# A staging place that changes home earlier, pair sums behind a tile's keys, and the keys' exponential taken from a relu

### Which function is being tuned?

```python
q = elu(x @ Wq.T) + 1;  k = elu(x @ Wk.T) + 1;  v = x @ Wv.T      # 16 heads of 64
KV = einsum('bshd,bshe->bhde', k, v)
out = einsum('bshd,bhde->bshe', q, KV) / (einsum('bshd,bhd->bsh', q, k.sum(1)) + 1e-6)
x = layernorm(x + out @ Wo.T)
h = silu(x @ (wg/127).T) * (x @ (wu/127).T)
x = layernorm(x + h @ (wd/127).T)
```

### What does the change do?

Three things. `NWB_C` goes from 18 to 15 and the pairs' slots come a little closer together (46/20 groups apart for 47/20); the stores of finished blocks get a lag of 5 for 4, and the transposes of the first two query chunks are issued in tile 5, those of the next two at the start of tile 6, where all four stood. VectorE's pair sums of a tile's second and third key slots are done after the fourth key group. ScalarE makes the keys' exponential in two passes, relu(-x) into a float32 buffer and then exp(-relu(-x)), and VectorE drops the minimum for keys. The buffer lies where the first x chunk of the output stage is loaded, so that load comes after the last key's exponential.

```diff
-NWB_C = 18
+NWB_C = 15
-PAIR_AT = tuple(1 + (47 * k) // 20 for k in range(24))
+PAIR_AT = tuple(1 + (46 * k) // 20 for k in range(24))
...
+        relu_k = at("relu_k", 201, [128, D], F32)
         x_f32 = at("x_f32", 201, [128, 2, D], F32)
...
                 elif c == 0:
-                    e.wait_ge(*xt_cast(NT - 1, 3))
+                    e.wait_ge(act_exp, kq_no["K", NT - 1, CPT - 1] + 1)
...
-                for g in {6: (0, 1, 2, 3)}.get(t, ()):
-                    transpose_q(g)
-                    load_q(g + CPT)
+                if t == 6:
+                    for g in (2, 3):
+                        transpose_q(g)
+                        load_q(g + CPT)
                 for n in range(12 if t <= TPS else 8):
                     k = pair_at(t, n, 1)
                     if k is not None and k + 2 < NBLK:
...
+                    if t == TPS + 1 and n == 5:
+                        for g in (0, 1):
+                            transpose_q(g)
+                            load_q(g + CPT)
-                    if t == NT - 1 and n == 0:
+                    if t == NT - 1 and n == 4:
                         load_x(0)
...
                 e.wait_ge(act_exp, n + 1)
-                if kind != "H":
+                if kind == "Q":
                     e.tensor_scalar_min(te, te, 1.0).then_inc(dve_min, 1)
-                    e.wait_ge(dve_min, n + 1 - 4 * CPT)
+                    e.wait_ge(dve_min, CPT * t + i + 1)
                 e.scalar_tensor_tensor(out, ps[p][:, cols], 0.0, te,
                                        ALU.max, ALU.add).then_inc(pair_free[p], 1)
...
                     k_fin(t, c)
-                    pair_sums(pair_at(t, c, 2))
+                    for n in {0: (0,), 3: (1, 2, 3)}.get(c, ()):
+                        pair_sums(pair_at(t, n, 2))
...
+                elif kind == "K":
+                    e.wait_ge(act_exp, n)
+                    e.activation(relu_k[:], ps[p][:], AF.Relu, scale=-1.0).then_inc(act_relu, 1)
+                    e.wait_ge(act_relu, 4 * CPT + CPT * (t - 2) + i + 1)
+                    e.activation(texp[:, n % 3, :], relu_k[:], AF.Exp, scale=-1.0
+                                 ).then_inc(act_exp, 1)
                 else:
                     e.activation(texp[:, n % 3, :], ps[p][:], AF.Exp).then_inc(act_exp, 1)
...
             def pair_casts(t, n):
-                k = pair_at(t, n, 4)
+                k = pair_at(t, n, 5)
```

### What did one profiled run look like?

One profiled execution on the slowest core, in us unless ns is written; L12 is line 12 of the kernel. 1 busy time (PEld: TensorE's weight loads), 2 busy tenths in 40 slices (PEclk: granted clock), 3 DMA queues, 4 the chain that ended last, 5 costly groups with the idle time before them and its releaser, 6 DMA issues.

```text
span 1429.1 us, 21333 instructions; the slowest of 8 cores (1422.0 to 1429.1 us)
## 1 busy us (share of the span) xinstructions
PE 1381.6 (97%) x6434; PEld 630.5 (44%) x6564; DVE 1053.4 (74%) x1402; ACT 478.9 (34%) x725; POOL 572.1 (40%) x442
## 2 busy tenths in 40 slices
PE   6999989869999999999999999999999999999998
PEld 2444434434444444444444444444444444444443
DVE  2756887767778989766789886768998675777533
ACT  4425546433335554000454500035551002455200
POOL 3716764655017677100555520035553002444200
PEclk9999999989999999999999999999999999999999
DMA  9977998665796885793575357445543742444111
GB/s 295 323 241 230 301 299 272 218 192 170 222 303 198 281 249 185 218 220 97 168 234 161 135 162 193 143 152 165 170 167 129 192 133 104 173 154 152 48 68 67
DMA packets 133648, 270.89 MB, mean 190 GB/s; under 512 B 74912, under 2 KB 74912, under 8 KB 133408
## 3 DMA queue, kind: packets, MB, share of 16 engines
q1 hardware_dynamic: 125472, 239.11, 54.7%
q10 hardware_dynamic: 8064, 30.41, 6.0%
HBM read 195.04 MB, written 57.67 MB: 177 GB/s over the span
## 4 chain that ended last, share of the span: by engine, by line
PE 92%; DMA 3%; DVE 2%; issue 1%; ACT 0%; SPq 0%; ACTq 0%; POOL 0%; DVEq 0%; POOLq 0%
PE ps L706 39%; PE ps L740 22%; PE ps L631 19%; PE ps L697 8%; PE ps L760 2%; DMA q_fm<-q_ld 1%; PE ps L658 1%; PE ps L794 1%; DMA w_stage<-wk 1%; PE ps L751 1%; DMA wst<-wgi 1%; PE ps L681 0%; DMA out<-outb 0%; DVE texp L904 0%; ACT texp L1267 0%
## 5 line engine op out<-in xcount | busy, mean ns | idle before, releaser
L706 PE MATMUL ps<-ln1T,ring_a 128*128 128x512 bf16 x992 | 239.0, 380 | 1.7
L1349 ACT ACTIVATE snap_g<-ps 128x512 f32<-128x512 f32 x144 | 85.8, 597 | 409.7 <-PE ps L706 407.3
L1520 POOL TENSOR_TENSOR stats<-stats,consts 128x1 f32<-128x1 f32 x64 | 36.3, 568 | 438.7 <-DVE stats L982 429.6
L706 PE MATMUL ps<-ln_sum,ring_a 128*128 128x512 bf16 x762 | 186.5, 379 | 3.1 <-ACT snap_g L1349 0.9
L740 PE MATMUL ps<-wd_sb,h_a 128*128 128x512 bf16 x731 | 164.8, 379 | 0.7
L740 PE MATMUL ps<-wd_sb,h_b 128*128 128x512 bf16 x727 | 164.6, 380 | 0.9
L706 PEld LDWEIGHTS ps<-ln1T,ring_a 128*128 128x128 bf16 x1024 | 100.0, 98 | 121.0 <-issue 1.3
L706 PE MATMUL ps<-ln1T,ring_b 128*128 128x512 bf16 x512 | 121.0, 380 | 0.0
L706 PEld LDWEIGHTS ps<-ln_sum,ring_a 128*128 128x128 bf16 x768 | 73.7, 98 | 97.5 <-issue 12.6
L1511 POOL TENSOR_TENSOR snap_g<-snap_g 128x512 f32<-128x512 f32 x48 | 60.8, 1267 | 138.7 <-ACT snap_g L1349 138.7
L1349 ACT ACTIVATE snap_u<-ps 128x512 f32<-128x512 f32 x144 | 83.6, 597 | 96.7 <-PE ps L706 50.3
(11 more groups left out here) (131 smaller groups left out, 2124.6 us busy)
## 6 DMA issues: line engine op xcount, KB each, us to landing
ring_a<-scr_gu SPq DMA_DIRECT2D x64, 896.0 KB, 5.2
ring_b<-scr_gu SPq DMA_DIRECT2D x32, 896.0 KB, 4.9
x_f<-x SPq DMA_DIRECT2D x32, 512.0 KB, 4.7
out<-outb SPq DMA_DIRECT2D x31, 512.0 KB, 2.9
wst<-wgi SPq DMA_DIRECT2D x24, 512.0 KB, 7.7
wst_w<-wdi SPq DMA_DIRECT2D x24, 512.0 KB, 7.2
xt_stage<-xt SPq DMA_DIRECT2D x18, 512.0 KB, 10.7
scr_q<-q_stage ACTq DMA_DIRECT2D x32, 256.0 KB, 6.0
```

The source lines that it names most:

```text
L706: mm = e.matmul(out, ring(n)[:, W_PART[i], j * 128:(j + 1) * 128], ln_operand(i, j), start=(j == 0 and not add), stop=(j == 3), skip_group ...
L1349: e.activation(snaps(b)[:, i, :], bank, AF.Copy).then_inc(act_snap, 1)
L1520: e.tensor_tensor(st[:, 15:16], st[:, 14:15], consts[:, 1:2], ALU.pow).then_inc(pool_rstd, 1)
```

### How fast was the old version?

| | |
|---|---|
| median of 3 runs (range) | 1433.76 us (1433.17 to 1434.41) |
| the profiled execution's own time | 1430.68 us |
| its span on the slowest core (all cores) | 1429.1 us (1422.0 to 1429.1) |
| TensorE busy | 1381.6 us, 97% |
| VectorE busy | 1053.4 us, 74% |
| ScalarE busy | 478.9 us, 34% |
| GpSimd busy | 572.1 us, 40% |
| 200 to 250 us: TensorE busy, granted clock | 46.19 of 50 us, 0.97 |
| 250 to 300 us | 45.70 of 50 us, 0.93 |
| 300 to 350 us | 38.74 of 50 us, 0.86 |

### What was predicted before the run?

TensorE was taken to bound the kernel: waits of 11.1 + 7.6 us and three slowed starts of 1.85 us make 24 us, less some 4 us of new short waits, 20 us gained: 1413 us, between 1406 and 1425.

### What happened to the run time?

The edit hardly moved the run time (-0.49%).

| | before | after |
|---|---|---|
| median of 15 runs each, one after the other | 1435.4 us | 1429.31 us |
| ratio to before, 95% interval | | 0.9951 [0.994, 0.9962] |
| profiled execution's own time | 1430.68 us | 1426.12 us |
| its spans, lowest to highest core | 1422.0 to 1429.1 us | 1411.6 to 1424.6 us |
| mean of the eight spans | 1425.6 us | 1418.9 us |

The ratio leaves out runs that a lower clock of a whole die disturbed. The kernel is faster by 0.49%, some 7 us; 20 us were forecast, and the measured time lies above the forecast range of 1406 to 1425.

The account below looks back on a forecast made before the run.

Parts of the forecast that it names:

- VectorE's waits: Value projections on TensorE waiting for VectorE to finish keys and free their PSUM pair: two waits, 7.6 us together, gone.
- the largest gap: TensorE's wait before the key-value product for ScalarE's copy of the values: 11.1 us, to be removed.
- it splits them in twos, so loads pass between: Query transposes into the third place's first home, issued two at a time so that weight loads get through between.
- ScalarE's second pass: About 1.03 us more in each of 24 key groups; ScalarE nearly full, but not beyond it.
- strongest other side: ScalarE nearly full frees keys' PSUM late in six tiles: about 30 us lost, 1440 us; chance of slower 0.06.
- Slowed starts: TensorE's 16 matmuls after each of three waits take 5.30 us against 3.45; 1.85 us each to be gained.
- New short waits: New waits expected on ScalarE or on a weight load, keeping some 4 us of the gain.
- a weight load behind two transposes: One named place, besides ScalarE, for new waits that together keep some 4 us.

Follow-up runs that it names:

- the staging part alone: Kernel before with third place moved at pair 15, closer pair slots, later stores, transposes in twos; minimum and pair sums as before: 1428.35 us, ratio 0.997.
- the keys' part alone: Changed kernel with pair slots, store lag, the third place's move and all four transposes put back as before: 1427.8 us, ratio 0.9951.

### Why was the prediction right in sign and wrong in size?

The main cause of the outcome: of two gains forecast, the one from VectorE's waits came, and the largest gap stayed on the slowest core. The kernel gained 0.49% (ratio 0.9951), and the keys' part with the pair sums' new place, run without any of the staging part, gained the same 0.49% (1427.8 us). The staging part was to remove the largest gap, 7.8 to 11.1 us by core in tile 6; after the change that gap was still 3.9 to 11.5 us, because two transposes stood ahead of the weight load of pair 21 and the first of these two was itself held up by the load let through in front of it. Moving those two transposes, one each behind the loads of pairs 21 and 22, cut the gap to 1.3 us or less on every core and brought the time to 1420.12 us (ratio 0.9913).

The ledger, as means over the eight cores of TensorE's waits for value copies, keys and queries in tiles 2 to 7:

| | the gap in tile 6 | other value copies | keys | queries | sum | mean span |
|---|---|---|---|---|---|---|
| before | 9.5 us | 0 | 7.4 | 0 | 16.9 | 1425.6 us |
| the staging part alone | 8.7 | 0.6 | 3.7 | 0.8 | 13.7 | 1423.1 |
| the keys' part alone | 10.6 | 1.4 | 0.7 | 0.2 | 12.9 | 1420.6 |
| after | 6.6 | 3.1 | 0.2 | 0.6 | 10.4 | 1418.9 |
| after, with the two transposes moved | 0.6 | 2.0 | 2.4 | 1.1 | 6.1 | 1412.6 |

From before to after the waits fell by 6.4 us and the mean span by 6.7 us, so the waits account for nearly all of the gain. In the mean the staging part did shorten the gap, by 3.0 us; new waits for value copies, 3.1 us, took that back, and on the slowest core the gap was 11.5 us, no shorter than the 11.1 before. Run alone, the staging part gained 0.3% (1428.35 us against 1433.17): it halved the key waits and hardly touched the gap.

- **The step that failed: "it splits them in twos, so loads pass between", counted as the end of the largest gap.** The prediction gave the four transposes no new lengths and only moved them earlier. They did start 15 us earlier, but the first and the third right behind 1 MB loads: on the slowest core they took 7.3, 3.6, 12.2 and 5.8 us, 28.9 in all against 16.4 on the slowest core before. One load did pass between: that of pair 20, for which the gap had waited before (issued at 279.27 us, before at 300.82). The load of pair 21 left at 301.38 us, before at 301.78, and the gap became the wait for it. The Trainium skill's page "DMA: Bandwidth & Descriptors", section "Queues, rings and completion order", says that a queue's descriptors are consumed in ring order on each DMA engine; the third transpose's lengths agree, 4.5 to 6.5 us where all four were issued in a row with no load ahead of the third, and 11.7 to 18.2 where the loads of two pairs stood ahead of it. The pairs' closer slots also ask for pair 21 one group (some 4 us) sooner; no run separates that, but the gap went when the two transposes moved and the slots stayed as they are.
- **VectorE's waits: right.** The forecast had them gone, and 7.3 to 7.6 us of key waits by core became 0 to 0.9. The reason was half right: with the minimum back on VectorE, and the rest as changed, no core waited for keys, so the missing minimum was not needed. The pair sums' new place did it together with the moved slots: the slots, with the rest of the staging part and the pair sums in their old place, left 3.6 to 3.9 us.
- **ScalarE's second pass: right that it does not bind.** It adds 24.5 us of ScalarE's time in tiles 2 to 7, and taking it out did not make the kernel faster (ratio 0.9969 with one pass, 0.9951 with two). The strongest other side, keys late in every tile and 1440 us, did not come.
- **Slowed starts: mis-sized.** The prediction added 1.85 us for each of three waits, because TensorE's first 16 matmuls behind one took 5.30 us in place of 3.45. On the slowest core before, all three waits were followed by such a start, and on the eight cores 20 of 24: the granted clock was 0.50 to 0.73 in the 5 us behind them, and 1.00 behind the other four. After the change 13 remain (0.50 to 0.68): one behind the gap in tile 6 on every core, and five behind a new wait near 216 us. So few were there to be had while the gap stood. With the two transposes moved and the gap gone, the mean span fell by another 6.3 us and the waits by only 4.4; the rest, some 2 us, is about one such start.
- **New short waits, estimated at 4 us: mis-sized.** The term named the right place, "a weight load behind two transposes", among others. That load alone kept 6.6 us in the mean and 11.5 on the slowest core: it is the gap. The rest came to 3.9 us in the mean. On every core a wait of 1.1 to 3.3 us appeared near 216 us, for a weight load issued at 199.24 that landed 14.5 us later on the slowest core, behind four query loads; query waits add 0.6 us in the mean.
- **One core was read for eight.** The core with the shortest gap, 3.93 us, had a span of 1411.6 us, near the predicted 1413; the one with 11.52 us had 1424.6. The time is the slowest core's, and the gap, which hangs on DMA, differed by 3.3 us from core to core before the change and by 7.6 after it, the key waits before by 0.3. Why the third transpose took 7.2 us on one core and 12.2 on another is open.

### What carries over to other kernels?

When a queue issues in program order, moving a transfer earlier changes what stands ahead of it: read the lengths of the transfers for the neighbours that they will have, not for those that they had. A wait for a transfer's end in such a queue holds everything behind it, so put it where the queue would stand still anyway, and look for the load whose consumer will be waiting. And where cores end several microseconds apart, size a gap on all of them; the gain is what the worst keeps.

### What did the runs show of the hardware?

Over all kernels and cores, each of the first four transposes of queries by DMA, 128x1024 two-byte elements, took 3.3 to 9.5 us with no weight load right ahead of it (before the change 3.3 to 5.8), 5.7 to 14.9 right behind 1 MB of loads on its queue, and 11.7 to 18.2 behind 2 MB. The ranges overlap, so other traffic has a share. The plain query load of the same 256 KB had a median of 3.0 to 3.7 us by core before the change; the Trainium skill's page "Advanced Engine Details and Errata", section "X-Bar Transpose (TRN2)", says that transposes are as fast as ordinary DMAs, and the shortest ones here agree. The exponential of a 128x1024 group took ScalarE 1.02 us from PSUM and 1.06 us from the float32 buffer of the second pass, so here the pass cost nearly the same from either place.
